# Reordered context attention and the end of the causal attention ahead of it, in a six-layer transformer kernel

## The edit

In the causal layer the roots of the next norm for chunks 0 and 1 move from the last half's group ki = 4 to behind the last copy of the output; their squares go from ScalarE to GpSimd. The first half's tokens of batch 1 are turned and projected within the last half (ki = 4 and 5), which leaves two turns and two projections at the end; chunk 2 also gets its mean and squares there, its variance between the last two projections, and chunk 0 its last product.
In the context layer the maxima start after batch 0's queries and run straight to the first shift; batch 1's four query tiles are made within units 0, 1 and 2. In a unit, two maxima come ahead of the first scores and two behind; VectorE reduces all four before it normalises the unit before; the copy of the turned shift moves from VectorE to ScalarE, and the shift is turned before the second scores. Projections are one tile a unit (two in unit 7), and the last one is split so that its first half comes ahead of the last values. The reciprocals get two buffers. The sums' bank is waited for by the reciprocal alone.

```diff
+    def last_half(hs, ki, x):
+
+        if hs == HALVES - 1 and ki in (4, 5) and x % 2 == 1:
+            return [("turn" if ki == 4 else "project", B - 1, x - 1)]
...
+            order += last_half(hs, ki, x) + next_norm(hs, ki, x)
+    order += [("out", HALVES - 1)] + [("turn", B - 1, x) for x in (1, 3)] + [("project", B - 1, x) for x in (1, 3)]
...
+                pool.wait_ge(*s["later_part"](8))
+                for ch in range(3):
+                    pool.wait_ge(*s["read"](nth["mean", ch] + 1))
+                    if ch == 2:
+                        pool.wait_ge(*s["made"](nth["var", 0] + 1))
+                    pool.tensor_tensor(next_squares(ch), chunk(xn_all, ch), chunk(xn_all, ch), ALU.mult).then_inc(yn["sq"].sem)
...
+                    pe.wait_ge(*s["read"](nth["out", 2 * QUADS * (b + 1) - 2 + half] + 1))
...
+                    pe.wait_ge(*s["read"](nth["turn", b, NCH + j] + 1))
...
+                    for kind, b, i in last_half(hs, ki, x):
+                        (turn_batch if kind == "turn" else project)(b, i)
...
-                for x in range(4):
+                for x in (1, 3):
                     turn_batch(B - 1, x)
-                for x in range(4):
-                    project(B - 1, x)
+                project(B - 1, 1)
+                pe.wait_ge(*yn["sq"](3))
+                pe.wait_ge(*s["expd"](QUAD * len(groups)))
+                for k in range(FT):
+                    mm = pe.matmul(third_var, c.mean_w[:], next_squares(2)[:, k, :], start=(k == 0), stop=(k == 1))
+                mm.then_inc(yn["var"].sem)
+                project(B - 1, 3)
...
-                    if hs == HALVES - 1 and ki == 4 and x == 0:
-                        for ch in (0, 1):
-                            act.wait_ge(*s["read"](nth["var", ch] + 1))
-                            act.activation(next_factor(ch), next_factor(ch), ACT.Ln, bias=c.eps[:, 0:1]).then_inc(yn["log"].sem)
-                        for ch in (0, 1):
-                            act.wait_ge(*yn["log"](ch + 1))
-                            act.activation(next_factor(ch), next_factor(ch), ACT.Exp, scale=-0.5).then_inc(yn["rstd"].sem)
                 copy_out(HALVES - 1)
+                for ch in (0, 1):
+                    act.wait_ge(*s["read"](nth["var", ch] + 1))
+                    act.activation(next_factor(ch), next_factor(ch), ACT.Ln, bias=c.eps[:, 0:1]).then_inc(yn["log"].sem)
+                for ch in (0, 1):
+                    act.wait_ge(*yn["log"](ch + 1))
+                    act.activation(next_factor(ch), next_factor(ch), ACT.Exp, scale=-0.5).then_inc(yn["rstd"].sem)
...
+                    for kind, b, i in last_half(hs, ki, x):
+                        (add_bias if kind == "turn" else finish)(b, i)
+                        if (kind, i) == ("project", 2):
+                            next_sum(2)
...
-                    if hs == HALVES - 1 and ki == 6 and x < 2:
-                        dve.wait_ge(*yn["rstd"](x + 1))
-                        for k in range(FT):
-                            to = chunk(xn_all, x)[:, k, :]
-                            ins = dve.tensor_tensor(to, to, next_factor(x), ALU.mult)
-                        ins.then_inc(yn["out"].sem)
                 norm(HALVES - 1)
-                for x in range(4):
+                for x in (1, 3):
                     add_bias(B - 1, x)
-                for x in range(4):
-                    finish(B - 1, x)
-                for ch in LATE:
-                    next_sum(ch)
+                finish(B - 1, 1)
+                dve.wait_ge(*yn["rstd"](1))
+                for k in range(FT):
+                    to = chunk(xn_all, 0)[:, k, :]
+                    ins = dve.tensor_tensor(to, to, next_factor(0), ALU.mult)
+                ins.then_inc(yn["out"].sem)
+                finish(B - 1, 3)
+                next_sum(3)
...
-        if u in (3, 5, 7):
-            out += [("project", *unit(u - 3)[:2], m) for m in range(FT)]
-        return out
+        return out + PROJECTED[u]
+
+
+    PROJECTED = [[("query", 0), ("query", 1)], [("query", 2)], [("query", 3)], [("project", 0, 0, 0)], [("project", 0, 0, 1)],
+                 [("project", 0, 1, 0)], [("project", 0, 1, 1)], [("project", 1, 0, 0), ("project", 1, 0, 1)]]
...
+                for n in range(4):
+                    round_query(0, n)
                 c.clear_stale(pool)
+                for n in range(4):
+                    round_query(1, n)
...
                     if n >= 2:
-                        pe.wait_ge(*s["read"](n - 1))
+                        last = order[n - 2]
+                        if last[0] == "query":
+                            pe.wait_ge(*s["q_raw"](4 + last[1] + 1))
+                        elif last[0] == "shift":
+                            pe.wait_ge(*s["turned"](nth_shift[last] + 1))
+                        else:
+                            pe.wait_ge(*s["read"](nth_read[last] + 1))
                     return ring_bank(what)
+
+                def later_query(what):
+                    m, j = q_tiles[what[1]]
+                    to = tile(what)
+                    pe.wait_ge(*yn["out"](NCH + j + 1))
+                    for k in range(FT):
+                        mm = pe.matmul(to, c.w("y_wq", k, m * P, P), chunk(xn_all, NCH + j)[:, k, :], start=(k == 0), stop=(k == 1))
+                    mm.then_inc(s["made"].sem)
 
                 def maxima(what):
                     _, b, t, m = what
                     to = tile(what)
                     if t % 4 == 0 and m == 0:
                         pe.wait_ge(*s["rounded"](4 * b + 2 * (t // 4) + 2))
+                    if b == 1 and t == 0 and m == 0:
+                        pe.wait_ge(*g["keys"](3))
                     pe.matmul(to, q16[b][:, m, t * P:(t + 1) * P], k_diag[:, b, m, :], start=True, stop=True).then_inc(s["made"].sem)
...
-                        pe.wait_ge(*s["read"](nth["shift", b, j] + 1))
+                        pe.wait_ge(*s["turned"](nth_shift["shift", b, j] + 1))
                     if x >= 2:
                         pe.wait_ge(*s["expd"](x - 1))
-                    elif half == 0:
-                        pe.wait_ge(*s["q_raw"](8))
+                    if x == 0:
+                        pe.wait_ge(*s["q_raw"](4))
...
-                        pe.wait_ge(*yn["log"](4))
-                    else:
-                        pe.wait_ge(*s["normed"](u))
+                        pe.wait_ge(*g["bias"](1))
+                        pe.wait_ge(*yn["cent"](1))
                     for to, of in ((den_tile, lambda r: ones[:]), (out_tile, lambda r: v_pair[:, b, r, :])):
+                        if u >= 1:
+                            pe.wait_ge(*s["den_inv" if to is den_tile else "normed"](u))
                         for i in range(QUADS):
                             mm = pe.matmul(to[i * 2 * DH:(i + 1) * 2 * DH, :], of(QUADS * m + i), probs[(2 * u + i // 2) % RING][:, i % 2, :],
                                            start=True, stop=True)
                         mm.then_inc(s["av"].sem)
...
+                def project_from(what, k, to):
+                    _, b, j, m = what
+                    pe.wait_ge(*s["normed"](FT * (NCH * b + j) + k + 1))
+                    return pe.matmul(to, c.w("y_wo", k, m * P, P), ot[b][:, k, col(j)], start=(k == 0), stop=(k == 1))
+
...
-                    pe.wait_ge(*s["normed"](FT * (NCH * b + j + 1)))
...
+                    project_from(what, 0, to)
+                    project_from(what, 1, to).then_inc(s["made"].sem)
...
+                pe.wait_ge(*yn["sum"](LATE + 1))
+                pe.matmul(mean_bank, c.mean_w[:], factor(LATE), start=True, stop=True).then_inc(yn["mean"].sem)
+                query(0)
...
+                pe.wait_ge(*yn["sq"](LATE + 1))
+                for k in range(FT):
+                    mm = pe.matmul(last_var, c.mean_w[:], squares[:, k, :], start=(k == 0), stop=(k == 1))
+                mm.then_inc(yn["var"].sem)
+                query(2)
+                query(3)
+                pe.wait_ge(*g["keys"](1))
+                pe.wait_ge(*g["kb"](1))
+                pe.wait_ge(*g["vd"](1))
+                for what in first_tiles[:4]:
...
-                for what in first_tiles[:-1]:
+                        mm = pe.matmul(last_var[:, m:m + 1], c.w("y_wo", k, m * P, P), c.v("y_bv", k), start=(k == 0), stop=(k == 1))
+                mm.then_inc(g["bias_in"].sem)
+                for what in first_tiles[4:-1]:
                     maxima(what)
-                pe.wait_ge(*yn["out"](4))
-                for n in range(4):
-                    query(1, n)
                 turn_shift(first_tiles[-1])
                 pe.wait_ge(*g["pairs"](2))
+                pe.wait_ge(*g["keys"](2))
                 for u in range(UNITS):
+                    tiles = beside(u)
+                    early = [what for what in tiles if what[0] == "max"]
+                    for what in early[:2]:
```

(146 more changed lines are left out.)

93 lines of the change are left out of this document (32 added, 61 removed).

## What the kernel has to compute

```python
def _layernorm(x, axis=-1, eps=1e-05):
    m = jnp.mean(x, axis=axis, keepdims=True)
    v = jnp.var(x, axis=axis, keepdims=True)
    return (x - m) / jnp.sqrt(v + eps)
...
    def _L1_attn_ref(x, Wqkv, bqkv, Wout, bout):
        import jax, jax.numpy as jnp
        import numpy as np
        import math
        DIM = 256
        N_HEADS = 16
        HEAD_DIM = DIM // N_HEADS
        B, S = (2, 512)
        b, s, d = x.shape
        qkv = jnp.einsum('bsd,hde->bhse', x, Wqkv) + bqkv[None, :, None, :]
        q, k, v = jnp.split(qkv, 3, axis=-1)
        score = jnp.einsum('bhsd,bhtd->bhst', q, k)
        causal = jnp.tril(jnp.ones((s, s), dtype=bool))
        score = jnp.where(causal[None, None], score, -jnp.inf)
        attn = jax.nn.softmax(score / jnp.sqrt(jnp.asarray(HEAD_DIM, x.dtype)), axis=-1)
        y = jnp.einsum('bhst,bhtd->bhsd', attn, v)
        y = jnp.transpose(y, (0, 2, 1, 3)).reshape(b, s, d)
        out = y @ Wout + bout
        return out
...
    def _L1_xattn_ref(x, y, wq, bq, wk, bk, wv, bv, wo, bo):
        import jax, jax.numpy as jnp
        import numpy as np
        N_HEADS = 16
        DIM_EMBED = 256
        DIM_CROSS = 192
        DIM_HEAD = DIM_EMBED // N_HEADS
        B, Sq, E = x.shape
        H, D = (N_HEADS, DIM_HEAD)
        q = (x @ wq + bq).reshape(B, Sq, H, D).transpose(0, 2, 1, 3)
        k = (y @ wk + bk).reshape(B, -1, H, D).transpose(0, 2, 1, 3)
        v = (y @ wv + bv).reshape(B, -1, H, D).transpose(0, 2, 1, 3)
        scores = jnp.einsum('bhqd,bhkd->bhqk', q, k) / jnp.sqrt(jnp.asarray(D, x.dtype))
        attn = jax.nn.softmax(scores, axis=-1)
        out = jnp.einsum('bhqk,bhkd->bhqd', attn, v)
        out = out.transpose(0, 2, 1, 3).reshape(B, Sq, E)
        return out @ wo + bo
...
    x = x + _L0_attn_ref(_layernorm(x, axis=-1), L0_attn_ln1_g, L0_attn_ln1_b, L0_attn_wq, L0_attn_wk, L0_attn_wv, L0_attn_wo, L0_attn_bo, L0_attn_ln2_g, L0_attn_ln2_b, L0_attn_w_ff1, L0_attn_b_ff1, L0_attn_w_ff2, L0_attn_b_ff2, L0_attn_w_d, L0_attn_b_d)
    x = x + _L0_xattn_ref(ctx_768, _layernorm(x, axis=-1), mask_BxS2_bk0, L0_xattn_ln_x_g, L0_xattn_ln_x_b, L0_xattn_ln_l_g, L0_xattn_ln_l_b, L0_xattn_qn_g, L0_xattn_kn_g, L0_xattn_Wq, L0_xattn_Wkv, L0_xattn_Wlkv, L0_xattn_Wo, L0_xattn_bo)
    x = x + _L0_ffn_ref(_layernorm(x, axis=-1), L0_ffn_wf, L0_ffn_uf, L0_ffn_bf, L0_ffn_wi, L0_ffn_ui, L0_ffn_bi, L0_ffn_wc, L0_ffn_uc, L0_ffn_bc, L0_ffn_wo, L0_ffn_uo, L0_ffn_bo, L0_ffn_in_c)
    x = x + _L1_attn_ref(_layernorm(x, axis=-1), L1_attn_Wqkv, L1_attn_bqkv, L1_attn_Wout, L1_attn_bout)
    x = x + _L1_xattn_ref(_layernorm(x, axis=-1), ctx_768, L1_xattn_wq, L1_xattn_bq, L1_xattn_wk, L1_xattn_bk, L1_xattn_wv, L1_xattn_bv, L1_xattn_wo, L1_xattn_bo)
    x = x + _L1_ffn_ref(_layernorm(x, axis=-1), L1_ffn_router_w, L1_ffn_w0_kernel, L1_ffn_w1_kernel, L1_ffn_wo_kernel)
```

## Where the time went without the edit

| what | value |
|---|---|
| time, median of 3 | 1703.83 us |
| the profiled execution's own time | 1703.28 us |
| its span in the profile | 1701.5 us |
| busy over the span: PE, DVE, ACT, POOL | 91%, 57%, 42%, 21% |
| last causal copy of the heads' output on ACT ends | 1066.89 us |
| first maxima matmul of the context layer | 1100.29 us |
| first score matmul of the context layer | 1116.52 us |
| last residual add of the context layer ends | 1204.44 us |
| PE waits from 1045 to 1206 us for L2249 (maxima) on DVE's reduce | 14.8 us, 16 times |

### Profiler output for the unedited kernel

The page is one execution under the profiler, slowest core; times in us unless marked ns, Lnnn a source line. Parts: engine busy times, 40 slices in busy tenths (PEclk is TensorE's granted clock), DMA queues, the critical chain, the costliest instruction groups (busy, mean ns, idle before and its releaser), DMA issues. The chain is left out here.

```text
span 1701.5 us, 19154 instructions
## 1 busy us (share of the span) xinstructions
PE 1547.4 (91%) x7002; PEld 845.2 (50%) x7002; DVE 962.8 (57%) x1507; ACT 714.3 (42%) x1250; POOL 358.7 (21%) x291
## 2 busy tenths in 40 slices
PE   6989999988998999887999998777779999999997
PEld 3744444432222244353455453322267888888885
DVE  4633123766775642337877783456468565574753
ACT  3344122543333342341666566221345544545441
POOL 0000000123122200206000000100204655655551
PEclk9989999999998999997999999988889999999999
DMA  6000000000000000064334310000302322222201
GB/s 266 1 1 0 0 0 4 1 0 1 0 1 1 0 0 0 0 129 58 102 50 59 44 14 1 3 1 1 124 0 66 100 77 94 76 86 80 86 9 50
DMA packets 38707, 67.54 MB, mean 40 GB/s; under 512 B 3864, under 2 KB 19288, under 8 KB 38232
## 3 DMA queue, kind: packets, MB, share of 16 engines
q1 hardware_dynamic: 38616, 66.33, 15.0%
HBM read 57.80 MB, written 8.39 MB: 39 GB/s over the span
## 5 line engine op out<-in xcount | busy, mean ns | idle before, releaser
L1965 ACT ACTIVATE arena<-psum 128x512 f32<-128x512 f32 (+3 forms) x384 | 165.0, 498 | 126.3 <-PE psum L1841 94.1
L2028 DVE TENSOR_REDUCE b_mx<-psum 128x1 f32<-128x512 f32 (+3 forms) x304 | 181.3, 653 | 45.3 <-PE psum L1819 34.4
L2632 POOL TENSOR_TENSOR m_w_rest<-m_w,m_w_high 128x512 fp32r<-128x512 f32 (+1 forms) x88 | 111.3, 1266 | 177.3 <-ACT m_w_high L2813 177.3
L3042 DVE TENSOR_TENSOR m_hidden<-m_gelu,psum 128x512 f32<-128x512 f32 (+1 forms) x88 | 60.4, 686 | 147.6 <-ACT m_gelu L2889 124.4
L2717 PE MATMUL psum<-m_x_high,m_w_high 128*128 128x512 f32 (+1 forms) x352 | 138.0, 392 | 2.9 <-issue 2.9
L2717 PE MATMUL psum<-m_x_high,m_w_rest 128*128 128x512 f32 (+1 forms) x352 | 137.9, 392 | 0.0
L2717 PE MATMUL psum<-m_x_rest,m_w_high 128*128 128x512 f32 (+1 forms) x352 | 137.8, 391 | 0.0
L2638 POOL TENSOR_TENSOR m_h_rest<-m_hidden,m_h_high 128x512 fp32r<-128x512 f32 (+1 forms) x88 | 122.2, 1389 | 59.0 <-ACT m_h_high L2827 59.0
L1196 ACT ACTIVATE x_probs<-psum 128x1024 f32<-128x1024 f32 x64 | 65.5, 1023 | 139.5 <-PE psum L948 139.5
L1339 DVE TENSOR_REDUCE x_mx<-psum 128x2 f32<-128x1024 f32 x64 | 77.0, 1219 | 56.1 <-PE psum L922 55.9
L2889 ACT ACTIVATE m_gelu<-psum 128x512 f32<-128x512 f32 (+1 forms) x88 | 52.4, 596 | 119.3 <-PE psum L2717 119.3
(11 more groups left out here) (527 smaller groups left out, 3004.3 us busy)
## 6 DMA issues: line engine op xcount, KB each, us to landing
m_w<-w SPq DMA_DIRECT2D x32, 512.0 KB, 4.6
m_wo<-wo SPq DMA_DIRECT2D x16, 512.0 KB, 3.9
weights_sb<-weights SPq DMA_DIRECT2D x2, 2820.0 KB, 12.3
m_w<-w SPq DMA_DIRECT2D x16, 344.0 KB, 4.7
b_q_stack<-b_q_dram SPq DMA_DIRECT2D x36, 128.0 KB, 7.0
b_k_stack<-b_k_dram SPq DMA_DIRECT2D x36, 128.0 KB, 7.6
weights_sb<-weights SPq DMA_DIRECT2D x1, 3328.0 KB, 12.9
b_q_dram<-b_q_parts SPq DMA_DIRECT2D x6, 512.0 KB, 3.7
```

Source lines behind the costliest of these rows:

```text
L1965: act.activation(probs[slot % RING][:, 0:n], score(slot)[:, 0:n], ACT.Exp, scale=SCALE).then_inc(s["expd"].sem)
L2028: dve.tensor_reduce(mx[:, part, qi, heads[0]:heads[0] + nh], tile(("piece", p))[:, 0:nh * keys].rearrange("p (h n) -> p h n", n=keys), AX, ...
L2632: pool.tensor_tensor(w_rest[:, n % W_RING, :, :, 0:H_N(n % HT)], raw_of(n), w_high[:, n % W_RING, :, :, 0:H_N(n % HT)].bitcast(F32), ALU.s ...
```

## Timing with the edit

Run time went down by 1.5%.

The kernel after takes 1678.05 us (median of four runs, 1674.90 to 1681.64) against 1704.39 us before (1703.50 to 1706.07). The ratio is 0.9845, 95% interval 0.9823 to 0.9867: 26.3 us less.

The account below looks back on a forecast made before the run. Neither TensorE nor VectorE was taken as full: they wait for each other in turn. Gains of 5.5, 13.5 and 14 us sum to 33, less 3 for new waits: 1674 us predicted, range 1664 to 1685.

Parts of the forecast that it names:

- three stretches: Causal end, context layer's start and its units: gains of 5.5, 13.5 and 14 us, 33 us in sum.
- waits of the new order: Whole change: 3 us taken off the 33 us of gain for waits that the new order makes.
- The start of the context layer: Layer's start to first scores: about 21.5 us instead of 35 as queries and other work leave, gain 13.5 us.
- The units: Context layer's units: TensorE and VectorE overlap at about 8.3 us a unit, less for the last two; gain 14 us.
- The causal end: End of causal layer: roots moved and less work at the end, against work moved into the loop; net gain 5.5 us.
- the 5 us of standing and the 2 for the clock: Causal end: TensorE's 5 us wait for ScalarE's roots goes, with some 2 us of low clock behind it.
- The work moved into the last half: Causal loop: two turns, two projections and one mean moved in cost about 5.5 us, TensorE being its limit.
- two projections less: Causal end: 3.6 us, with one row sum less against one variance matmul added, some 4 us gained.
- The way to a slower end: Units: three quarters of 66 us TensorE work at half clock adds 50 us, about 1720 us; slower had chance 0.02.

## Afterwards

### Why the forecast time held, and which of its steps did not

The measured time, 1678.05 us, is 26.3 us under 1704.39. I had forecast 1674, 30 us under 1703.83, in a range of 1664 to 1685: 33 us of gain in three stretches less 3 us for waits of the new order. The three stretches gained 4.05, 13.4 and 10.9 us, 28.4 in all. That the time came out so near is in part luck: what was missed is a low clock, not waits, and the 3 us taken off for waits covered most of it.

**The main cause is the order within the eight units of the context layer.** TensorE makes a tile of scores and VectorE reduces it to maxima, through a ring of two banks; VectorE also has 4.05 us of reciprocal and product in each unit. Before, the maxima matmuls came last in a unit and the reductions behind that product, so TensorE stood behind both (ten waits of up to 2.2 us in the units, 10.8 us in all; none is noted after the change), and then VectorE stood for the next sums (14.4 us). Now VectorE reduces while TensorE makes scores and values, and normalises while TensorE makes the second scores and a projection. With that order alone put back, the layer took 121.6 us instead of 98.9, and with it and the queries put back 123.2, as before the change (123.1). So it is worth 22.7 us, or 23.7 with the queries ahead, of the 24.3 us that the context layer gained. By the medians of the whole kernel, which also hold what the other layers do, it is 17.4 us (1695.47 against 1678.05) or, with the queries as well, 21.0 us (1699.06) of the 26.3. In units 1 to 5, 12.0 us of it is time that TensorE no longer stands, and 14.1 us is clock: the same matmuls took 51.6 us at a granted clock of 0.74 in the old order and 37.4 us at 1.00, the level of 2.4 GHz, in the new one. Whether TensorE's order or VectorE's matters more was not tried separately, and neither the single projections nor the split of the last one was taken back alone. The copy of the shift put back on VectorE made the units 2.6 us longer (79.6 against 77.1), 1.8 us of it a last projection that ran at a low clock, so its move is worth about 1 us.

The Trainium skill, page "TensorE: Matmul & The Clock Gate", section "HAM oscillation — how this bites in real kernels", describes a loop in which each wait throttles the array, so that the next piece of work starts slow as well. The trace agrees, with VectorE in the place of the DMA that the page has: in the old order TensorE stood at most 2.2 us at a time for the reductions, and behind such a wait in unit 1 the clock was 0.50 for 9 us; over units 1 to 5 it was 0.74 with the waits and 1.00 without.

**The start of the context layer: right in time, wrong as a cause.** The forecast was that queries leaving the way to the first scores gain 13.5 us there; that stretch lost 13.4. But the work was moved, not hidden: in unit 0 the two query tiles took 6.44 us while VectorE stood for 6.8. With the four tiles put ahead again the start was 10.5 us longer and the units 9.9 shorter, 0.6 us in all, and the kernel took 1677.33 us. The forecast booked the 13.5 us for the queries' move, and as a net gain that is the wrong move: with the queries ahead the start was 2.9 us shorter than before the change (32.3 against 35.2), and the units had nearly all of the gain (67.1 against 87.9).

**The units: forecast 14 us, measured 10.9.** Units 1 to 5 were forecast at 8.3 us each and took 8.1. The step that failed is unit 0, counted like the others: it took 11.7, since the clock had fallen to 0.50 at about 1097 us, behind eight maxima matmuls with gaps of 0.2 to 0.6 us and a wait of 1.2 us, and came back only at 1110. With these gaps filled by matmuls that serve nothing else it stayed at 1.00, unit 0 took 7.2 us and the kernel 1673.14 us. I had named the clock as the danger to the whole layer and did not price it in the likely case of the units.

**The causal end: forecast 5.5 us, measured 4.05.** That ScalarE's roots held TensorE up was right: put back alone, they cost 7.1 us in that stretch (the kernel 1682.72 us), near the 5 us of standing and the 2 for the clock that the forecast had: TensorE stood 4.6 us, and then a projection took 3.73 us at a clock of 0.50 instead of 1.95. The work moved into the last half cost 5.0 us there (with the roots in their old place 25.7 us, against 20.7 before the change, from VectorE's reciprocal of the last half but one to that of the last), forecast 5.5. What was missed is the clock at the end, where two projections less were to bring 4 us and brought 1.9: the first of the two late projections took 3.33 us, at 0.50 in part, behind short waits on VectorE. In three of the six traces with the new causal end it ran at full clock, and the stretch took 28.6 us instead of 30.3: a gain of 5.8 us. Without the roots' move the rest of the change in this layer is a loss in this stretch, 37.4 us against 34.3; part of the work that it brings here is taken from the start of the context layer.

Two of the six instructions that make the roots on ScalarE are table loads, 1.28 us each. The Trainium skill, page "ScalarE: Activation LUTs", section "What ACT_TABLE_LOAD costs", states about 1283 ns for the load, and the trace agrees. The same page's section "Table sets: the hidden batching unit" counts one load for a logarithm followed by an exponential; here there was one ahead of the two logarithms and one ahead of the two exponentials, and the measurement decides.

The way to a slower end, three quarters of the units' TensorE work at half clock, did not come about: after unit 0 the clock was 1.00 to the end of the layer. With the old order within the units a clock of 0.74 in units 1 to 5 (by that mean, an estimate, about half of the time at 0.50) shows that the danger was real; it cost 14 us there, not 50.

### What to carry to other kernels

When two engines hand short tiles to each other through a ring, put the consumer's reads of the ring ahead of its long instructions, and spread the producer's tiles between its own long work; ask for each engine what it does while the other has its long piece. Judge such an order by the granted clock as well as by the waits: here removing 12 us of waits gave 26. A shorter stretch ahead of a loop is a gain only if the work that left it runs beside something; read both stretches together.

### What the runs showed of the hardware that was not expected

Matmuls that serve nothing but to fill TensorE's gaps made the stretch behind them faster: twelve of 128x512 bf16 kept the clock at 1.00 over 15 us, and the next unit took 7.2 us instead of 11.7. The kernel took 1673.14 us against 1678.05, with intervals that overlap. And the clock behind one and the same wait is not settled by the wait: behind 3.35 us of standing at the end of the layer the last projection took 1.98 us in three traces, and 3.4 to 3.8 us in the four others. Such a difference (some 1.7 us each, here and at the late causal projection) may be part of why runs of one kernel lie several us apart (1674.90 to 1681.64 for the kernel after); the layers ahead of the change alone differ by up to 7 us between the traces (the causal layer's last reciprocal but one starts at 1043.5 to 1050.6 us).
